# Expert stage of a two-layer gated model, cut into two halves of the tokens and woven into the attention layers around it

## What was changed

The expert stage is done for tiles 0 to 3 and tiles 4 to 7 apart. The first half's normalization, transposes and router products are put into slots 6 and 7 of layer one's last group and its draining slots; its weights, own part and mix, and the second half, go into the filling slots of layer two, where xT is also made in two halves, the second of them at slot (0, 0). The router gives its logits by token at once, with the bias as one more row of the product. GpSimd splits the first weights of layer two in the last slots of layer one. The last product's weights are rounded tile by tile, 128 rows in every two slots of layer two's last group. New buffers lie over memory that is free at that time. In the diff `at(g, s, a, b)` is true in slot (a, b) alone, LAST is 7 and GROUPS is 8.

```diff
@@ attn_pool, slot @@
+                if isinstance(g, int) and g * SLOTS + s >= UNITS - 3:
+                    i = g * SLOTS + s - (UNITS - 3)
+                    if i == 0:
+                        pool.wait_ge(L.kv_mm, KEY_TILES * GROUPS)
+                        pool.wait_ge(L.q_mm, UNITS)
+                    piece1(pool, layers[1], 0, i)
+                if at(g, s, LAST, 6):
+                    norm_pool(pool, 1, [0])
@@ attn_pe, slot @@
+                if at(g, s, GROUPS, 0):
+                    moe_columns(pe, 3)
...
+                if at(g, s, LAST, 7):
+                    moe_columns(pe, 0)
+                if at(g, s, GROUPS, 1):
+                    moe_router(pe, 0)
+                    moe_router(pe, 1)
+                if at(g, s, GROUPS, 2):
+                    moe_router(pe, 2)
+                    moe_router(pe, 3)
...
+                if at(g, s, LAST, 7):
+                    moe_columns(pe, 1)
...
+                if at(g, s, LAST, 7):
+                    moe_columns(pe, 2)
...
@@ attn_act, slot @@
+                if at(g, s, GROUPS, 0):
+                    moe_column_copy(act, 2)
+                    moe_column_copy(act, 3)
...
+                if at(g, s, LAST, 7):
+                    moe_column_copy(act, 0)
+                    moe_column_copy(act, 1)
@@ attn_dve, slot @@
+                if at(g, s, LAST, 7):
+                    moe_normalize(dve, 0)
+                if at(g, s, LAST, 6):
+                    stats(dve, 1, [0])
...
@@ attn1_sp, slot @@
+                if at(g, s, -1, 3):
+                    moe_load(sp, 1)
+                if isinstance(g, int) and g == LAST and s % 2 == 0:
+                    wait(sp, w_quant, s // 2)
+                    sp.dma_start(fwv[:, :], fw[s // 2 * P:(s // 2 + 1) * P, :]).then_inc(fw_in, 16)
...
@@ attn1_pool, slot @@
+                if at(g, s, -1, 4):
+                    norm_pool(pool, 2, [0])
...
+                if at(g, s, -1, 7):
+                    norm_pool(pool, 2, [1])
...
+                if isinstance(g, int) and g == LAST:
+                    weight_scaling(pool, s // 2, s % 2)
...
@@ attn1_pe, slot @@
+                if at(g, s, -1, 2):
+                    moe_kept(pe, 0)
+                    for i in range(HT):
+                        moe_mix(pe, i)
+                if at(g, s, -1, 4):
+                    for i in range(HT, TILES):
+                        moe_columns(pe, i)
+                    for i in range(HT, TILES):
+                        moe_router(pe, i)
+                    for i in range(HT):
+                        pre1_columns(pe, i)
+                    pe.wait_ge(tr_lo, NCT + TILES + HT)
+                if at(g, s, -1, 5):
+                    moe_kept(pe, 1)
+                if at(g, s, -1, 6):
+                    for i in range(HT, TILES):
+                        moe_mix(pe, i)
...
+                if at(g, s, 0, 0):
+                    for i in range(HT, TILES):
+                        pre1_columns(pe, i)
+                    pe.wait_ge(tr_lo, NCT + 2 * TILES)
+                if isinstance(g, int) and g >= LAST and g * SLOTS + s - LAST * SLOTS in (2, 4, 6, 8):
+                    weight_columns(pe, (g * SLOTS + s - LAST * SLOTS) // 2 - 1)
...
@@ attn1_act, slot @@
+                if at(g, s, -1, 2):
+                    moe_exp(act, 0)
+                    moe_kept_copy(act, 0)
+                if at(g, s, -1, 4):
+                    for i in range(HT, TILES):
+                        moe_column_copy(act, i)
+                    moe_exp(act, 1)
+                    for i in range(HT):
+                        pre1_high(act, i)
+                if at(g, s, -1, 5):
+                    moe_kept_copy(act, 1)
+                if at(g, s, 0, 0):
+                    for i in range(HT, TILES):
+                        pre1_high(act, i)
+                if isinstance(g, int) and g >= LAST and g * SLOTS + s - LAST * SLOTS in (2, 4, 6, 8):
+                    weight_copy(act, (g * SLOTS + s - LAST * SLOTS) // 2 - 1)
...
@@ attn1_dve, slot @@
+                if at(g, s, -1, 2):
+                    moe_largest(dve, 0)
+                    stats(dve, 1, [1])
+                    moe_chosen(dve, 0)
+                    moe_normalize(dve, 1)
+                    moe_own(dve, 0)
+                    moe_mixed(dve, 0)
+                    stats(dve, 2, [0])
+                if at(g, s, -1, 4):
+                    moe_largest(dve, 1)
+                    pre1_columns_dve(dve, 0)
+                    moe_chosen(dve, 1)
+                if at(g, s, -1, 5):
+                    moe_own(dve, 1)
+                if at(g, s, -1, 6):
+                    moe_mixed(dve, 1)
+                if at(g, s, -1, 7):
+                    stats(dve, 2, [1])
+                if at(g, s, 0, 0):
+                    pre1_columns_dve(dve, 1)
...
+                if isinstance(g, int) and g == LAST:
+                    weight_rounding(dve, s // 2, s % 2)
...
+        pre1_bank = [s_bank[0], s_bank[1], t_bank[0], q_bank, d_bank, t_bank[1], q_bank, d_bank]
+
+        def pre1_rows(t):
+            return xn1[:, t % HT, :]
+
+        def pre1_columns(pe, t):
+            pe.wait_ge(xn_ready, 2 * TILES + t + 1)
+            if t == TILES - 1:
+                pe.wait_ge(tr_lo, NCT + TILES + HT + 1)
+            for c in range(NC):
+                mm = pe.transpose(pre1_bank[t][:, c * P:(c + 1) * P], pre1_rows(t)[:, c * P:(c + 1) * P], ident[:, :])
+            mm.then_inc(tr_mm, 1)
+
+        def pre1_high(act, t):
+            act.wait_ge(tr_mm, NCT + TILES + t + 1)
+            act.copy(cols(xT, t)[0], pre1_bank[t][:, :].rearrange("p (c n) -> p c n", c=NC)).then_inc(tr_hi, 1)
+
+        def pre1_columns_dve(dve, h):
+            for i in range(HT + 2):
+                if i < HT:
+                    t = h * HT + i
+                    if t >= HT:
+                        dve.wait_ge(tr_mm, NCT + TILES + t - HT + 1)
+                    normalize(dve, 2, t, pre1_rows(t)).then_inc(xn_ready, 1)
+                if i >= 2:
+                    t = h * HT + i - 2
+                    hi, lo = cols(xT, t)
+                    dve.wait_ge(tr_hi, NCT + TILES + t + 1)
+                    dve.tensor_tensor(lo, pre1_bank[t][:, :].rearrange("p (c n) -> p c n", c=NC), hi.bitcast(F32),
+                                      ALU.subtract).then_inc(tr_lo, 1)
...
+        def row_blocks(ap):
+            return ap.rearrange("p (b k) -> p b k", k=QBLK)
+
+        def row_wide(which):
+            return fwm[:, which, :].unsqueeze(2).to_broadcast([P, NBLK, QBLK])
+
+        def weight_rounding(dve, i, part):
+            if part == 0:
+                largest, twice, inverse = [fwm[:, j, :] for j in range(3)]
+                dve.wait_ge(fw_in, (i + 1) * 16)
+                link(dve, dve.tensor_reduce(largest, row_blocks(fwv[:, :]), AX.X, ALU.max, apply_absolute_value=True))
+                link(dve, dve.tensor_scalar(largest, largest, LEAST, None, ALU.max))
+                dve.tensor_scalar(inverse.bitcast(U32), largest.bitcast(U32), EXP_MASK, EXP_MASK, ALU.bitwise_and,
+                                  ALU.bitwise_xor)
+                link(dve, dve.tensor_scalar(twice.bitcast(U32), largest.bitcast(U32), EXP_MASK, None,
+                                            ALU.bitwise_and))
+                dve.tensor_scalar(twice, twice, 0.5, None, ALU.mult).then_inc(w_unit, 1)
+            else:
+                dve.wait_ge(w_scaled, i + 1)
+                link(dve, dve.tensor_scalar(fwv[:, :], fwv[:, :], 3.0, -3.0, ALU.min, ALU.max))
+                link(dve, dve.tensor_scalar(fwa[:, :].bitcast(U32), fwv[:, :].bitcast(U32), EXP_MASK, None,
+                                            ALU.bitwise_and))
+                link(dve, dve.tensor_scalar(fwa[:, :], fwa[:, :], 0.5, ROUND, ALU.max, ALU.mult))
+                dve.tensor_tensor(fwv[:, :], fwv[:, :], fwa[:, :], ALU.add).then_inc(w_rounded, 1)
+
+        def weight_scaling(pool, i, part):
+            if part == 0:
+                pool.wait_ge(w_unit, i + 1)
+                pool.tensor_tensor(row_blocks(fwv[:, :]), row_blocks(fwv[:, :]), row_wide(2), ALU.mult)\
+                    .then_inc(w_scaled, 1)
+            else:
+                pool.wait_ge(w_rounded, i + 1)
+                pool.tensor_tensor(fwv[:, :], fwv[:, :], fwa[:, :], ALU.subtract).then_inc(w_step, 1)
+                pool.wait_ge(w_step, i + 1)
+                wait(pool, w_mm, i)
+                pool.tensor_tensor(row_blocks(fwb[:, :]), row_blocks(fwv[:, :]), row_wide(1), ALU.mult)\
+                    .then_inc(w_quant, 1)
+
+        def weight_columns(pe, i):
+            pe.wait_ge(w_quant, i + 1)
+            pe.wait_ge(layers[1].kt_lo, 2 * GROUPS)
+            wait(pe, w_copied, i)
+            for c in range(NC):
+                mm = pe.transpose(w_bank[:, c * P:(c + 1) * P], fwb[:, c * P:(c + 1) * P], identb[:, :])
+            mm.then_inc(w_mm, 1)
+
+        def weight_copy(act, i):
```

(233 more changed lines are left out.)

116 lines of the change are left out of this document (8 added, 108 removed).

## The program it belongs to

```python
def L0_xattn(latents, context, ...):          # 32 heads of 128, 8 key/value heads, RMS norm of q and k
    kv = concatenate([context, latents], axis=1)      # 64 + 256 keys
    q, k, v = latents @ Wq, kv @ Wk, kv @ Wv
    return softmax(rms(q) @ rms(k).T * scale) @ v @ Wo

def L0_ffn(h, router_weight, router_bias, expert_bias):
    scores = softmax(h @ router_weight.T + router_bias)          # 64 experts
    topk_w, topk_idx = top_k(scores, 8)
    w_dense = zeros((T, 64)).at[arange(T)[:, None], topk_idx].add(topk_w)
    return h * topk_w.sum(-1, keepdims=True) + w_dense @ expert_bias

# L1_xattn: the same form, but the keys and values come from the context alone (64 keys)
def L1_ffn(x, weight, bias):
    return quantize_mxfp4(x) @ quantize_mxfp4(weight).T + bias   # blocks of 32, nearest E2M1 value

x = x + tanh(g_xattn[0]) * L0_xattn(layernorm(x), ctx)
x = x + tanh(g_ffn[0]) * L0_ffn(layernorm(x))
x = x + tanh(g_xattn[1]) * L1_xattn(layernorm(x), ctx)
x = x + tanh(g_ffn[1]) * L1_ffn(layernorm(x))
```

## Baseline

| | |
|---|---|
| time, median of three | 1485.84 us |
| the profiled execution's own time | 1488.44 us |
| its span | 1486.7 us |
| PE busy | 1362.8 us (92%) |
| DVE busy | 981.8 us (66%) |
| ACT busy | 851.0 us (57%) |
| POOL busy | 864.2 us (58%) |
| chain that ended last | PE 78%, DVE 10%, ACT 3% |

### Profiler output for the unedited kernel

One profiled execution on the slowest core, in us unless ns is written; L12 is line 12 of the kernel. 1 busy time (PEld: TensorE's weight loads), 2 busy tenths in 40 slices (PEclk: granted clock), 3 DMA queues, 4 the chain that ended last, 5 costly groups with the idle time before them and its releaser, 6 DMA issues.

```text
span 1486.7 us, 25975 instructions
## 1 busy us (share of the span) xinstructions
PE 1362.8 (92%) x7558; PEld 1147.8 (77%) x7560; DVE 981.8 (66%) x2389; ACT 851.0 (57%) x2233; POOL 864.2 (58%) x1042
## 2 busy tenths in 40 slices
PE   5789999999999999999999975689999999999836
PEld 4678888888888888888888752478888888888712
DVE  5256556566565665665665659757777777877886
ACT  3356565665565665665655532267767767767600
POOL 5476475475575674764854526256766766766333
PEclk9899999999999999999999996799999999999965
DMA  3011010010010110100100002011111111111001
GB/s 115 15 36 36 1 51 22 0 56 14 21 36 13 35 28 7 49 21 0 61 24 1 1 4 80 9 50 51 51 42 49 49 43 49 49 43 35 1 1 56
DMA packets 27381, 48.68 MB, mean 33 GB/s; under 512 B 3841, under 2 KB 3969, under 8 KB 27330
## 3 DMA queue, kind: packets, MB, share of 16 engines
q1 hardware_dynamic: 27330, 48.06, 10.3%
HBM read 45.95 MB, written 2.10 MB: 32 GB/s over the span
## 4 chain that ended last, share of the span: by engine, by line
PE 78%; DVE 10%; ACT 3%; issue 3%; POOL 1%; DMA 1%; DVEq 0%; SPq 0%; ACTq 0%; POOLq 0%
PE q_bank L277 9%; PE q_bank L279 9%; PE q_bank L278 9%; PE d_bank L277 6%; PE d_bank L279 6%; PE d_bank L278 6%; PE o_bank L277 4%; PE o_bank L279 4%; PE o_bank L278 4%; PE s_bank L895 3%; PE t_bank L484 3%; PE s_bank L277 2%; PE s_bank L279 2%; PE s_bank L278 2%; PE t_bank L318 2%
## 5 line engine op out<-in xcount | busy, mean ns | idle before, releaser
L427 POOL TENSOR_TENSOR probs<-probs,rs 128x512 f32<-128x512 f32 x128 | 133.2, 1041 | 212.3 <-DVE rs L716 212.3
L616 ACT ACTIVATE probs<-s_bank,nb,rq 128x320 f32<-128x320 f32 x256 | 156.5, 619 | 157.0 <-DVE nb L707 157.0
L277 PE MATMUL q_bank<-xT_lo,wq_hi 128*128 128x512 f32 x480 | 196.0, 408 | 4.7 <-DVE vc_lo L787 4.3
L279 PE MATMUL q_bank<-xT_hi,wq_hi 128*128 128x512 f32 x480 | 190.6, 397 | 0.0
L278 PE MATMUL q_bank<-xT_hi,wq_lo 128*128 128x512 f32 x480 | 190.5, 397 | 0.0
L293 POOL TENSOR_TENSOR rq<-rq_var,mhalf 128x8 f32<-128x8 f32 x64 | 105.6, 1651 | 96.4 <-DVE rq_var L326 96.3
L301 POOL TENSOR_TENSOR sq<-sq 128x512 f32<-128x512 f32 x64 | 82.6, 1291 | 126.7 <-ACT sq L309 126.6
L741 DVE TENSOR_TENSOR qT_lo<-q_bank,qT_hi 128x512 fp32r<-128x512 f32 x60 | 41.5, 691 | 166.4 <-ACT sq L309 166.4
L309 ACT ACTIVATE sq<-q_bank 64x512 f32<-64x512 f32 x240 | 142.2, 592 | 8.8 <-PE t_bank L318 6.0
L703 DVE TENSOR_REDUCE nmx<-s_bank 128x1 f32<-128x320 f32 x256 | 112.8, 482 | 2.0
L277 PEld LDWEIGHTS q_bank<-xT_lo,wq_hi 128*128 128x128 f32 x480 | 90.7, 189 | 28.1 <-DVE vc_lo L787 6.1
(11 more groups left out here) (284 smaller groups left out, 4267.8 us busy)
## 6 DMA issues: line engine op xcount, KB each, us to landing
raw_a<-in_wq SPq DMA_DIRECT2D x64, 256.0 KB, 2.7
raw_a<-in_wkv SPq DMA_DIRECT2D x32, 256.0 KB, 2.8
raw_o<-in_wo SPq DMA_DIRECT2D x32, 256.0 KB, 2.8
raw_o<-in_wo SPq DMA_DIRECT2D x8, 512.0 KB, 3.5
raw_a<-in_wo SPq DMA_DIRECT2D x8, 512.0 KB, 3.6
xs<-in_x SPq DMA_DIRECT2D x8, 256.0 KB, 5.0
out<-xs SPq DMA_DIRECT2D x8, 256.0 KB, 2.0
rows_in<-in_fw SPq DMA_DIRECT2D x1, 1024.0 KB, 5.7
```

Source lines behind the costliest of these rows:

```text
L277: pe.matmul(dst, lhs[0], rhs[1], start=start, stop=False)
L279: return pe.matmul(dst, lhs[0], rhs[0], start=False, stop=stop)
L427: pool.tensor_tensor(p2[:, :, 0:256], p2[:, :, 0:256], r2.to_broadcast([P, 2, 256]), ALU.mult)\
L616: act.activation(probs[:, par, j, 0:320], s_bank[j % 2][:, 0:320], ACT.Exp, bias=nb[:, par, j:j + 1], scale=rq[:, head, tile:tile + 1], ac ...
```

## On the chip

The edit cost 1.1% of the run time.

The changed kernel took 1505.07 us (median of four runs, 1502.35 to 1505.86), against 1487.46 us for the kernel before in the same runs: a ratio of 1.0112, with a 95% interval from 1.0081 to 1.0143. The profiled spans differ likewise, 1504.0 and 1486.7 us.

A forecast was written before the change was run, and what follows sets the result against it. The prediction took a serial chain of DVE work between the layers to bound the kernel where the change acts first. It summed 1485.8 - 28 + 13 to about 1471 us, with a range of 1457 to 1482 us.

The forecast's parts named there:

- The term for the rounding in layer two: Layer two's last group: rounding adds about 4 us of DVE per tile, 16 us over eight slots; 13 us given back.
- The step that failed: Layer two's last group: TensorE waits for a DVE-to-GpSimd chain before each weight tile's transposes; no size of its own.
- the strongest way to the other side: Waits cost 6 us in layer one's tail, 20 us or more in last group; chain 80 us; 1502 us; slower 0.08.
- The term between the layers: Layer one's last sum to layer two's first scores: 61 us where 89.6 us stood, a gain of 28 us.
- Layer one's tail: Last slots of layer one: first half's norm, transposes and router logits fit slots with room, about 2 us more.
- From layer one's last sum to the first half of xT: Between the layers: some 33 us until the first half of xT is ready.
- From there to the first scores: First half of xT to layer two's first scores: about 26 us, in which DVE does the second half.
- DVE would set the new chain: Between the layers: DVE's second-half work, about 26 us, outlasts the filling slots' query projections, about 23 us.
- the old rounding's leaving the gap: Between the layers: the weights' rounding goes from DVE's chain, put at 13 us as a whole.

## Looking back

### Why the prediction was wrong

The forecast was 1471 us, 15 us faster; the kernel took 1505 us and is 1.1% slower. The range (1457 to 1482 us) did not hold it. Two terms of the sum were mis-sized, by about as much each. Between the layers 28 us were forecast and 12.0 us were left once the pipeline ran; the rounding in layer two was put at 13 us and cost 29.3 us by the traces, 32 us by the times. Either error alone would have used up the 15 us; the slowdown took both, and most of the second was one wait.

**The cause of the slowdown** is a wait in TensorE's own order. In layer two's last group each tile of the last weights goes DVE, GpSimd, DVE, GpSimd, and then to TensorE's transposes. DVE's second part stands at the end of one slot, and the transposes near the start of the next, ahead of most of TensorE's work in it. DVE cannot end a slot before TensorE has, because the output sum stands before the rounding. So TensorE always came first and stood still: 27.0 us in four waits, up to 8.6 us each. With the same work and only the transposes and their copies one slot later, those waits were 4.8 us and the ratio to the kernel before fell from 1.0112 to 0.9957, 23 us, which turns the loss into a gain of 0.4%. That is the main cause of the measured outcome. With the transposes left in their slots but reading a constant, all rounding still done, the ratio was 0.9968. The Trainium skill, page "Trainium Architecture — The Big Picture", section "Inside one NeuronCore", says that each engine has its own instruction stream and that they synchronize only through semaphores; the trace agrees, and shows the other side of it: within one stream, ready matmuls stood behind a wait for up to 8.6 us.

**The term for the rounding in layer two.** The prediction gave back 13 us for it: about 16 us of DVE work, with some room in the first slots. The whole measured 32 us (ratio 1.0112 with it, 0.9897 with the rounding left out altogether). The work itself was not sized too low: DVE's passes took 3.4 us a tile, 14 us in all, and with the transposes one slot later the whole costs 0.60%, 9 us (4 to 14 us), with 4.8 us of waits still in it; DVE is then busy 19 of 20 us in the stretch. The step that failed is the wait of TensorE: it was named in the prediction in one sentence and given no price of its own. Its least size follows from the order of the code: TensorE ends a slot, then DVE adds the output sum (0.7 us) and runs four passes of rounding (about 2 us), then GpSimd two passes (1.27 and 1.06 us), about 5 us a tile and 20 us for four. These durations are from the changed kernel's trace; the page before has GpSimd passes of the same shape at 1.04 and 1.29 us. The changed kernel's trace has 6.6 us from TensorE's last matmul to the transposes in one such wait, and 27.0 us in four. The prediction named the losing case as the strongest way to the other side, at 1502 us: 6 us lost in layer one's tail (9.7 measured) and 80 us for the new chain, which leaves a gain of 4 us in front of the pipeline (12.0 measured), and 20 us or more lost in the last group (29.3). In kind this is what happened, and slower had a chance of only 0.08. That was too little for the waits that it could see in the diff.

The stall was also passed on. ScalarE's copy of the transposed weights is the first thing in its slot, so it waited 28.2 us in all for TensorE, with the scores' copy behind it, and DVE waited 12.2 us for those.

**The term between the layers.** The prediction had 89.6 us shrink to 61 us, counted from layer one's old last sum to layer two's first scores. It measured 71.9 us (889.02 to 960.95 us), a gain of 17.6 us, not 28. The parts:

- Layer one's tail was said to grow by 2 us and grew by 9.7 us. TensorE waited 2.4 us for the normalized rows in front of its first transposes (the first line below). Its granted clock then fell, to 0.54 and 0.61 from 872 to 876 us, where it is 1.00 in the kernel before, so that the output product behind the wait took 4.4 us instead of 2.9. The four router products took 5.2 us and the transposes 1.7. With those taken out of the tail the clock stayed at 1.00 and the tail was back at its old end (888.1 us). Done behind the tail instead, they took 10.6 us there, and the time was the same within what can be measured (ratio 1.0117 against 1.0112). The slots were thought to have room. They had hardly any for TensorE: 9.7 us were added there to take 10.6 us away behind it, so this part of the weave hid next to nothing.
- From layer one's last sum to the first half of xT it was 37.6 us (898.73 to 936.3 us), with 33 us forecast. It was not DVE that set this. For 13.2 us DVE waited for TensorE (the second line below), which did the second half's transposes and router products at a granted clock of 0.50. One tile's router product (eight matmul records in the trace, without the bias row) took 1.90 us here and up to 1.03 us at the full clock in the tail.
- From there to the first scores it was 24.6 us, with 26 us forecast. That part was right.
- The first scores were taken for the end of the gap. They were not: TensorE waited in the same slot for the second half of xT. GpSimd's two small passes for its norm stood behind a fold of squares and a split of weights and ended at 964.1 us. From there to the sums of squares that end slot (0, 2) another 5.6 us were lost against the kernel before; 12.0 us were left once the pipeline ran. That this wait took them is read from the trace; no run tested it.

```profile
871.32 0.66 PE L1626 MATMUL q_bank<-ident,xf 128*128 128x128 f32 x4 [2.38 <-DVE xf L1272]
929.50 0.42 DVE L1677 TENSOR_REDUCE qf<-t_bank 128x4 f32<-128x256 f32 x1 [13.20 <-PE t_bank L1638]
```

The stretch did become shorter, as forecast: with the rounding left out of layer two, the kernel was 1.03% faster than before, 15 us. But that DVE would set the new chain was wrong, as the 13.2 us show, and how much of the gain the weave brings is open. No run separates it from the old rounding's leaving the gap, which the prediction put at 13 us of its 28. In the kernel before, DVE's passes for it ran from 897.08 to 913.41 us, while TensorE was at the transposes and router products until about 910.3 us; so not all of their 16 us were to be had by the removal alone, and some of the gain may be nothing else. The sum of the two terms as measured in the traces is 12.0 us gained and 29.3 us lost, 17.3 us in all, the difference of the two spans.

### What to carry to other kernels

When work is woven into a pipeline whose engines run in fixed order, price not only the busy time that it adds but where each consumer stands relative to its producer: a consumer placed at the start of a slot whose producer ends the slot before stalls everything behind it, on every engine that has such a consumer. Here one slot of distance, with not one instruction more or less, was worth 23 us. And look for room on the engine that will do the woven work: moving TensorE's work into slots that TensorE nearly fills only moved the time here.

### What the runs showed of the hardware

The granted clock between the layers fell and stayed low while TensorE was busy again. Busy times of the changed kernel (length, PE, PEld, DVE, ACT, POOL, then the granted clock, the DMA share and GB/s):

```profile
890.00:900.00 10.00, 8.70 (x46) 6.96 (x44) 2.68 (x4) 0.00 (x0) 0.00 (x0) 1.00 0.01 2
900.00:910.00 10.00, 5.83 (x10) 2.68 (x11) 9.53 (x35) 0.99 (x2) 1.26 (x2) 0.64 0.00 0
910.00:920.00 10.00, 9.23 (x34) 6.84 (x33) 5.12 (x12) 2.71 (x6) 2.38 (x5) 0.50 0.00 0
920.00:930.00 10.00, 9.47 (x39) 8.45 (x38) 0.46 (x2) 0.00 (x0) 0.00 (x0) 0.50 0.00 0
930.00:940.00 10.00, 7.55 (x25) 6.07 (x26) 8.00 (x28) 3.13 (x6) 0.00 (x0) 0.50 0.01 2
```

TensorE stood idle for 4.8 us before 903.5 us, and from 910 to 940 us it ran at 0.50 of full speed, the 1.2 GHz level, although it was busy for 9.2 and 9.5 of 10 us in the first two of these stretches; its matmuls there were 512, 128 and 64 columns wide. It was back at the full clock during the next run of 512-column matmuls, near 940.5 us. A piece of those took 0.43 us before that and 0.24 us after it. The Trainium skill, page "TensorE: Matmul & The Clock Gate", section "Wait — 56ns, not 53.3ns?", gives 426.7 and 215.7 ns from start to start for 512 columns at the two levels; the first agrees with the trace, the second is a little under its 0.24 us. Work in this gap was therefore dearer than the same work in a full stretch, by 0.9 us for each tile's router product.

The same work did not always get the same clock. In the kernel with the first half's router behind layer one, it was 1.00 from 918 to 920 us, during the same router products after transposes of 128 columns, and back at 0.50 from 922 us on, though TensorE had been busy without a pause since 917.9 us.

The clock fell behind the waits in the last group too. In the five windows of 10 us from 1370 to 1420 us the changed kernel was granted 0.70, 0.96, 0.72, 0.77 and 0.57, and the kernel with the rounding left out, whose last group starts within 0.5 us of the same time, 1.00, 1.00, 0.83, 0.58 and 0.50. So part of what a wait cost may be the slower matmuls behind it; no run separates the two.
